# First expert layer of a decoder kernel: result rows scattered to token order by GpSimd with numbers carried along, loaded by SyncE, and five angle passes moved ahead of the groups

## The chip, the cores and the metric

One core of one Trainium2 chip runs the whole kernel in one launch. The metric is device time in microseconds (us): the median of several runs. Engines are named as in the profile: PE is TensorE (PEld its weight loads), DVE is VectorE, ACT is ScalarE, POOL is GpSimd, SP is SyncE.

## The reference

The reference is a two-layer decoder over 2048 tokens of width 256 (16 row blocks of 128). The part that matters is the first layer's expert feed-forward:

```
sel  = top_k(sigmoid(x @ gate.T) + bias, 2)          # 2 of 8 experts for each token
xq   = mxfp8_qdq(routed tokens * weight)             # blocks of 32 share a power-of-two scale
h    = silu(xq @ w1.T) * (xq @ w3.T);  hq = mxfp8_qdq(h)
y    = hq @ w2.T                                     # in expert order
out  = silu(x @ sw1.T) * (x @ sw3.T) @ sw2.T + y[first copy of the token] + y[second copy]
x    = layernorm(x + out)
```

The second layer's cross attention needs cosines and sines of position times frequency. Their angles are prepared inside this stage, by eight passes over 128x2048 values.

## The kernel before

The function `sparse_mx_stage` holds the stage. Every token is copied for its two experts, and the 4096 copies get places in a buffer in DRAM (`xbuf`) sorted by expert: 40 tiles of 128 rows, unused rows being zero. Each engine has its own program, in order; semaphores tie them.

**Quantise.** For eight pairs of row blocks, ACT scales the tokens (`weighted`), DVE quantises 128x1024 values with a chain of nine instructions (`quantise`, lines 869 to 885, 1234, 1235), and POOL issues four indirect DMAs for each pair (line 1325), one for 128 copies, that scatter rows of 256 bf16 values into `xbuf` by the indices `slot_u`. Between them the shared expert's first eight blocks run on PE (`shared_up` L1012, `shared_transposed` L1018, `shared_down` L1025), with DVE's multiply (L1242) and its add into the accumulator `acc`, stored in `xT` (L1246).

**Groups.** Ten groups of four tiles. SP loads 512 rows into `xs` (L989) once all scatters have landed; PE transposes them (L1045), ACT copies (L1142), PE multiplies by the tile's expert (L1053), ACT takes the silu (L1147), DVE multiplies (L1258) and quantises: its instructions for one group are four multiplies, the limits of the block scales (L869 to 872), the clip of the group before (L884, L885), and the rounding of this one (L878, L879, L1271). POOL has one subtraction of 128x1024 values for each group (L1332), which starts when L1271 is done and which the clip one period later waits for. PE transposes and multiplies by the second matrix (L1063, L1072), ACT copies the result to `ysb` (L1157), and SP stores it to `ybuf` in DRAM in expert order (L992). The groups 4 to 7 are a loop with register operands; the others are written out.

**Tail.** When all stores have landed, POOL gathers for each of 16 blocks the two result rows of each token (two indirect DMAs, L1340), four blocks ahead. DVE goes through `for r in range(FIRST, NB)`: the multiply of shared block r (L1242), one of the eight angle passes (L1183 to 1196), the add of shared block r-1 (L1246), and then for two blocks `combine` (two adds of gathered rows, L1280, and the statistics, L154 to 157) and `normalise` (L1286). The latter needs a reciprocal root from POOL (L1349), and in POOL's program the gathers for block b+4 stand behind the root of block b and ahead of that of b+1. ACT turns the angles into sines (L1114, L1115) at its end. All engines meet at a barrier before the next stage.

`Chain.link` makes DVE wait until its own last instruction is done.

Of the kernel before, what the change touches and what calls it, by code (L numbers as in the profile page):

```python
# [14 lines left out]
P = 128  # L15
NB = 16
# [874 lines left out]
def sparse_mx_stage(nc, g, w, th, q, w13q, w2q, pos_dram, cos_t, sin_t, zeroed, xbuf, ybuf, ahead):  # L891
# [9 lines left out]
    FIRST, DEPTH = 8, 4  # L901
# [3 lines left out]
    with ExitStack() as ctx:  # L905
# [12 lines left out]
        xq = sb("xq", [P, NB, K, D], BF16)  # L918
# [7 lines left out]
            ("xs", [P, T, D]), ("xeT", [P, T, KC, P]), ("hq", [P, T, F]), ("hqT", [P, T, F // P, P])))  # L926
# [5 lines left out]
        got = [sb(f"got{i}", [P, K, D]) for i in range(DEPTH)]  # L932
# [16 lines left out]
            sem("up_done"), sem("ssilu"), sem("sh_ready"), sem("sT_done"), sem("sT_in"), sem("sy_done"), sem("acc_ready"))  # L949
        xs_in, y_stored = [sem(f"xs_in{u}") for u in range(2)], [sem(f"y_stored{u}") for u in range(2)]  # L950
# [23 lines left out]
        with nc.Block() as block:  # L974
            @block.sync
            def _(sp):
                w.fetch(sp)
                sp.dma_start(pos[:], pos_dram).then_inc(angles_in, 16)
                sp.dma_start(freq[:], g["freq_dram"]).then_inc(angles_in, 16)
                for loads in ahead:  # L980
                    loads.fetch(sp)
                sp.wait_ge(scattered, 16 * K * NB)

                def period(j, u, has):
                    k = 2 * j + u
                    if has(0):
                        if not isinstance(k, int) or k >= 2:
                            sp.wait_ge(xe_done, k - 1)
                        sp.dma_start(xs[u][:], xbuf[bass.ds(k * T * P, T * P), :].rearrange("(t p) d -> p t d", p=P)).then_inc(xs_in[u], 16)  # L989
                    if has(-3):  # L990
                        sp.wait_ge(y_in, 2 * (k - 2))
                        sp.dma_start(ybuf[bass.ds((k - 3) * T * P, T * P), :].rearrange("(t p) d -> p t d", p=P),  # L992
                                     ysb[1 - u][:]).then_inc(y_stored[1 - u], 16)

                groups(period, sp, 0, 3)
# [108 lines left out]
            def _(act):  # L1104
# [31 lines left out]
                def period(j, u, has):  # L1136
                    k = 2 * j + u
                    if has(1):
                        act.wait_ge(xe_done, k + 2)
                        if has(-1):  # L1140
                            act.wait_ge(h_done, T * k)
                        nc.scalar.copy(xeT[1 - u].rearrange("p t c s -> p (t c) s"), ps_x[:]).then_inc(xe_in, 1)  # L1142
                        for t in range(T):
                            act.wait_ge(h_done, T * (k + 1) + t + 1)
                            if has(0):
                                act.wait_ge(h_ready, T * k + t + 1)
                            nc.scalar.activation(sl[t][:], ps_h[t][:, 0:F], ACT.Silu).then_inc(silu_ready, 1)  # L1147
                    if has(-1):
                        act.wait_ge(qh_done, k)
                        if has(-3):  # L1150
                            act.wait_ge(y_done, 2 * (k - 2))
                        nc.scalar.copy(hqT[1 - u].rearrange("p t c s -> p (t c) s"), ps_q[:]).then_inc(qh_in, 1)
                        for i in range(2):
                            act.wait_ge(y_done, 2 * (k - 1) + i + 1)
                            if i == 0 and has(-3):
                                act.wait_ge(y_stored[1 - u], 16 * (j + (u - 1) // 2))
                            nc.scalar.copy(ysb[1 - u][:, 2 * i:2 * i + 2, :], ps_y[i]).then_inc(y_in, 1)  # L1157
# [17 lines left out]
            def _(dve):  # L1175
# [51 lines left out]
                def quantise(i):  # L1227
                    v, m = (a.rearrange("p r k (n j) -> p (r k n) j", j=MXBL) for a in (xv[i % 2], xm))
                    q = xq[:, QROWS * i:QROWS * i + QROWS].rearrange("p r k (n j) -> p (r k n) j", j=MXBL)
# [6 lines left out]
                    mx_clip(nc, cx.link, q, v, xmost[:, :]).then_inc(xq_ready, 1)  # L1236
                    cx.end()
# [38 lines left out]
                def combine(b):  # L1276
                    dve.wait_ge(acc_ready, b + 1)
                    dve.wait_ge(got_in[b % DEPTH], 16 * K * (b // DEPTH + 1))
# [39 lines left out]
            def _(pool):  # L1318
                pool.wait_ge(slots_ready, 1)
                pool.wait_ge(zeroed.sem, zeroed.total)  # L1320
                for b in range(NB):
# [6 lines left out]
                def period(j, u, has):  # L1328
                    k = 2 * j + u
                    if has(0):  # L1330
                        pool.wait_ge(hm_ready, k + 1)
                        nc.gpsimd.tensor_tensor(hv[u][:], hv[u][:], hm[u][:], ALU.subtract).then_inc(hr_ready, 1)  # L1332

                groups(period, pool, 0, 0)

                def gather(b):
                    if b >= DEPTH:
                        pool.wait_ge(sums, K * (b - DEPTH + 1))
                    for k in range(K):
                        nc.gpsimd.indirect_dma_start(got[b % DEPTH][:, k, :], None, ybuf,  # L1340
                                                     bass.IndirectOffsetOnAxis(ap=slot_u[:, k, b:b + 1], axis=0)).then_inc(got_in[b % DEPTH], 16)

                for u in range(2):
                    pool.wait_ge(y_stored[u], 16 * (G // 2))
                for b in range(DEPTH):
                    gather(b)
# [874 lines left out]
def build(nc, t, out):  # L2221
    with ExitStack() as ctx:
        g = {}
        sb = lambda n, s, dt=F32: ctx.enter_context(nc.sbuf_tensor(n, s, dt))
        for n, s in (("X", [P, NB, D]), ("ident", [P, P]), ("half", [P, 2]), ("causal", [P, P]), ("mhalf", [P, 1]), ("iota", [P, NH]),
                     ("tri", [P, P]), ("number", [P, TILES]), ("zero", [P, 4 * D])):
            g[n] = sb(n, s)
        for n in ("ident_b", "tri_b", "ones_b"):
# [7 lines left out]
        scratch = {n: nc.dram_tensor(n, (rows * P, D), dt, kind="Internal").ap() for n, rows, dt in (  # L2236
            ("mx_in", MXTILES, BF16), ("mx_out", MXTILES, F32), ("moe_in", TILES + 1, F32), ("moe_out", TILES, F32))}
        zero_mx = ZeroRows(nc, ctx, "mx", scratch["mx_in"], g["zero"][:].bitcast(BF16), MXTILES // 8)
        zero_moe = ZeroRows(nc, ctx, "moe", scratch["moe_in"], g["zero"][:], (TILES + 1) // 4)
# [53 lines left out]
        sparse_mx_stage(nc, g, w_mx, th, mxq, w13q, w2q, t["pos"], cos_t, sin_t, zero_mx, scratch["mx_in"], scratch["mx_out"], ahead=[w_a1])  # L2293
# [85 lines left out]
```

## Time and profile before

| | us |
|---|---|
| median of 3 runs (2047.46 to 2048.21) | 2048.04 |
| the profiled execution | 2044.33 |
| its span, first to last instruction | 2042.2 |
| groups, first multiply of DVE to last copy of ACT | 517.0 to 613.3 |
| tail, to the end of the last normalisation | 613.3 to 680.5 |
| next stage's first load | 686.8 |

Times inside the profile count from the start of the span. A row of the timeline gives start, duration, engine, line, operation, output<-input, and in brackets how long the engine had been idle before and what it waited for. The stage takes some 270 us of the 2042; the other stages are not touched by the change.

### The profile page before, as it was taken

How to read it: one execution, taken by the hardware profiler on the slowest of the kernel's cores; microseconds unless marked ns; L12 is line 12 of the kernel's file. 1: busy time of each engine (PE TensorE's matmuls, PEld its weight loads, DVE VectorE, ACT ScalarE, POOL GpSimd, SP SyncE). 2: the span in 40 equal slices, each digit the busy share in tenths (PEclk: the TensorE clock that was granted, in tenths of full speed). 3: DMA queues.
4: the chain of work that ended last, by engine and by line, in shares of the span. 5: the costliest groups of instructions: out<-in, count | busy, mean ns of one | idle time of the engine just before them, and what ended most of it. 6: DMA issues, size and time to landing. Idle time of an engine off the chain costs nothing. (4 is left out here: it accounts for less than half of the span.)

```text
span 2042.2 us, 29827 instructions
## 1 busy us (share of the span) xinstructions
PE 1653.7 (81%) x8294; PEld 1092.3 (53%) x8294; DVE 1185.5 (58%) x2772; ACT 882.0 (43%) x2794; POOL 675.0 (33%) x662
## 2 busy tenths in 40 slices
PE   4878789644556488879999999999998787999965
PEld 3555544432333366646666666666665654777743
DVE  2888658678887455546666566665665321333255
ACT  3665610141441378735555455555455222333311
POOL 0333256124227210143434344434342075000174
PEclk9988889576877699979999999999999788999988
DMA  3111710010222000200000000000010522333332
GB/s 104 42 39 39 304 52 0 1 50 28 68 78 75 29 13 10 114 13 7 7 5 5 5 8 8 5 5 5 8 47 0 170 94 96 104 104 104 93 105 81
DMA packets 68154, 108.53 MB, mean 53 GB/s; under 512 B 9723, under 2 KB 55323, under 8 KB 67355
## 3 DMA queue, kind: packets, MB, share of 16 engines
q1 hardware_dynamic: 58371, 83.23, 12.2%
q0 software_dynamic: 8704, 23.08, 3.6%
q10 hardware_dynamic: 1008, 1.31, 0.2%
q8 instruction: 39, 0.64, 0.1%
q14 instruction: 32, 0.26, 0.0%
HBM read 59.99 MB, written 41.31 MB: 50 GB/s over the span
## 5 line engine op out<-in xcount | busy, mean ns | idle before, releaser
L1594 ACT ACTIVATE x_prob<-x_s,x_nb,x_rs 128x256 f32<-128x256 f32 x256 | 142.5, 562 | 183.5 <-DVE x_nb L1703 183.2
L510 ACT ACTIVATE a_prob<-a_ps_s,a_nmax 128x128 f32<-128x128 f32 x512 | 180.9, 399 | 17.9 <-DVE a_nmax L601 17.9
L2203 POOL DMA_INDIRECT m_got<-moe_out,m_slot_u x64 | 61.5, 961 | 237.6 <-DMA moe_out<-m_ysb 210.9
L1504 PE MATMUL x_s<-x_kT,x_qT 128*128 128x256 f32 x512 | 134.4, 386 | 0.0
L1761 POOL TENSOR_TENSOR xT<-x_own,x_other 128x512 f32<-128x512 f32 x64 | 81.0, 1265 | 161.2 <-DVE x_other L1646 136.1
L1522 PE MATMUL x_o<-x_pT,x_v 128*128 128x512 f32 x256 | 123.4, 605 | 6.3 <-ACT x_pT L1602 6.3
L1453 PE MATMUL x_F<-w_x_wq,x_xT 128*128 128x512 f32 x256 | 121.9, 599 | 7.1 <-ACT x_kT L1585 7.1
L1928 PE MATMUL m_bank<-mxq,xT 128*128 128x352 f32 x256 | 97.4, 512 | 31.6 <-DVE m_hs L2121 31.1
L510 ACT ACTIVATION_READ_ACCUMULATOR a_prob<-a_ps_s,a_nmax 128x1 f32 x512 | 122.3, 239 | 0.0
L1530 PE MATMUL x_p<-w_x_wo,xT 128*128 128x256 f32 x512 | 113.2, 379 | 0.0
L2135 DVE TENSOR_TENSOR m_h<-m_bank,m_sl 128x176 f32<-128x176 f32 x79 | 27.0, 342 | 142.5 <-ACT m_sl L2081 142.5
L1982 PE MATMUL m_bank<-w_ex_gu,m_xTt 128*128 x316 | 109.6, 470 | 0.0
L1530 PEld LDWEIGHTS x_p<-w_x_wo,xT 128*128 128x128 f32 x512 | 96.1, 190 | 12.9 <-issue 0.5
L1707 DVE RECIPROCAL x_rsum<-x_sums 128x2 f32<-128x2 f32 x128 | 21.2, 166 | 129.3 <-ACT x_prob L1594 129.3
L1504 PEld LDWEIGHTS x_s<-x_kT,x_qT 128*128 128x128 f32 x512 | 90.5, 195 | 8.0
L1701 DVE TENSOR_REDUCE x_mx<-x_s 128x2 f32<-128x512 f32 x128 | 87.6, 684 | 11.2 <-PE x_s L1504 7.4
L1711 DVE TENSOR_SCALAR x_prob<-x_prob,x_rsum 128x256 f32<-128x256 f32 x256 | 90.1, 393 | 4.5
L1515 PEld LDWEIGHTS x_p<-ident,x_prob 128*128 128x128 f32 x512 | 62.5, 142 | 47.7 <-issue 42.0
L2045 ACT ACTIVATE m_sls<-m_bank 128x176 f32<-128x176 f32 x64 | 20.3, 317 | 143.1 <-PE m_bank L1928 143.1
L1991 PE MATMUL m_bank<-w_ex_down,m_hT 88*128 x316 | 81.3, 379 | 0.5 <-ACT m_hT L2076 0.5
L2196 POOL DMA_INDIRECT moe_in<-X,m_slot_u x64 | 62.5, 977 | 57.6 <-DVE m_slot_u L230 38.4
L1515 PE MATMUL x_p<-ident,x_prob 128*128 128x128 f32 x512 | 78.0, 275 | 4.2 <-DVE x_prob L1711 4.2
(320 smaller groups left out, 4018.2 us busy)
## 6 DMA issues: line engine op xcount, KB each, us to landing
moe_in<-zero SPq DMA_DIRECT2D x20, 512.0 KB, 13.9
m_xs<-moe_in SPq DMA_DIRECT2D x79, 128.0 KB, 2.0
moe_out<-m_ysb SPq DMA_DIRECT2D x79, 128.0 KB, 1.7
a_wv<-in_L_ffn_mxw SPq DMA_DIRECT2D x12, 512.0 KB, 3.7
w_ex_gu<-in_L_ffn_expert_gu SPq DMA_DIRECT2D x1, 5632.0 KB
mx_out<-mx_ysb SPq DMA_DIRECT2D x10, 512.0 KB, 3.2
a_xs<-X SPq DMA_DIRECT2D x32, 128.0 KB, 2.9
w_ex_down<-in_L_ffn_expert_down SPq DMA_DIRECT2D x1, 2816.0 KB
```

Of the source, the lines that this page charges most:

```text
L510: m = nc.scalar.activation(prob[:, h, :], ps_s[:, bank, at, :], ACT.Exp, bias=nmax[:, bank, at:at + 1], accum_out=sums[u][:, h:h + 1])
L1453: m = nc.tensor.matmul(F[bank].rearrange("p r d -> p (r d)"), x[:, kc, :], w[:, kc, :], start=kc == 0, stop=kc == KC - 1)
L1504: m = nc.tensor.matmul(ps_s[i % 2][:, e, :], qT[u][:, h // REP, h % REP, :], kT[u][:, h // REP].rearrange("p t s -> p (t s)"), start=True, ...
L1515: m = nc.tensor.transpose(ps_p[:, kt, e, :], prob[i % 2][:, e, kt * P:(kt + 1) * P], ident[:])
L1522: m = nc.tensor.matmul(ps_o.rearrange("p r d -> p (r d)"), v[u][:, kt, j * HD:(j + 1) * HD], pT[j % 2][:, kt].rearrange("p r s -> p (r s)" ...
L1530: m = nc.tensor.matmul(ps_y, oT[:, h, :], wo[:, h, :], start=h == 0, stop=h == H - 1)
L1594: m = nc.scalar.activation(prob[i % 2][:, e, :], ps_s[i % 2][:, e, :], ACT.Exp, bias=nb[:, h:h + 1], scale=rs[u][:, h:h + 1], accum_out=su ...
L1701: nc.vector.tensor_reduce(mx[:, hs], ps_s[i % 2][:], AX.X, ALU.max).then_inc(S["max_ready"], 1)
L1711: m = nc.vector.tensor_scalar(prob[i % 2][:, e, :], prob[i % 2][:, e, :], rsum[:, h:h + 1], None, ALU.mult)
L1928: m = nc.tensor.matmul(ps_h[e % 2], xT[:, r, kc, :], wsg[:, kc, e, :], start=kc == 0, stop=kc == KC - 1)
L1982: m = nc.tensor.matmul(ps_h[u], xTt[u][:, kc, :], weg[:, kc, bass.ds(e, 1), :].rearrange("p a f -> p (a f)"), start=kc == 0, stop=kc == KC ...
L1991: m = nc.tensor.matmul(ps_y[u], hT[u][:, i, :], wed[:, bass.ds(e, 1), i, :].rearrange("p a d -> p (a d)"), start=i == 0, stop=i == 1)
```

## The change

Each row in `xbuf` gets two more bf16 columns, which hold one 32-bit number: where the row's result belongs in token order. A constant table of these numbers is loaded (`marks`), and POOL copies it into the quantised rows before the first scatter. In each group DVE takes the number from the loaded rows, with a maximum against a spare place for unused rows (128x4 values), into `place_u`, and POOL, behind its subtraction, scatters the results of the group before by four indirect DMAs of 128 rows. SP's stores of results are gone. `ybuf` is longer, its last 4096 rows being in token order, and SP loads them with one plain DMA of 256 KB a block, eight blocks ahead, into memory that `hv` and `hm` no longer need. POOL's gathers in the tail are gone. Five of the eight angle passes stand in front of the groups on DVE, and the other three in the first three rounds of the tail.

```diff
+MXW = D + 2
+MXSPARE = MXTILES * P
...
-    FIRST, DEPTH = 8, 4
+    FIRST, DEPTH, GAP = 8, 8, 5
...
-        xq = sb("xq", [P, NB, K, D], BF16)
+        xq = sb("xq", [P, NB, K, MXW], BF16)
...
-        got = [sb(f"got{i}", [P, K, D]) for i in range(DEPTH)]
+        got = [a[:, K * i:K * (i + 1), :] for a in hv + hm for i in range(T // K)]
...
@@ block.sync
+                sp.dma_start(marks[:], marks_dram).then_inc(marks_in, 16)
...
-                    if has(-3):
-                        sp.wait_ge(y_in, 2 * (k - 2))
-                        sp.dma_start(ybuf[...], ysb[1 - u][:]).then_inc(y_stored[1 - u], 16)
-                groups(period, sp, 0, 3)
+                    if not isinstance(k, int) or k >= 2:
+                        sp.wait_ge(xe_done, k - 1)
+                        sp.wait_ge(place_ready, k - 1)
+                    sp.dma_start(xs[u][:], xbuf[...]).then_inc(xs_in[u], 16)
+                def values(b):
+                    sp.dma_start(got[b % DEPTH][:], ybuf[MXSPARE + b * P * K:MXSPARE + (b + 1) * P * K, :]...).then_inc(got_in[b % DEPTH], 16)
+                groups(period, sp, 0, 0)
+                for u in range(2):
+                    sp.wait_ge(y_stored[u], 16 * T * (G // 2))
+                for b in range(NB):
+                    if b >= DEPTH:
+                        sp.wait_ge(sums, K * (b - DEPTH + 1))
+                    values(b)
@@ block.vector, period of a group
+                        dve.wait_ge(marks_in, 16)
+                        dve.wait_ge(xs_in[u], 16 * j + 16)
+                        nc.vector.tensor_tensor(place_u[:, bass.ds(k * T, T)].unsqueeze(2), xs[u][:, :, D:MXW].bitcast(F32),
+                                                spare[:, bass.ds(k * T, T)].unsqueeze(2), ALU.max).then_inc(place_ready, 1)
...
+                for i in range(GAP):
+                    angles(i)
                 groups(period, dve, 0, 1)
...
-                    angles(r - FIRST)
+                    if r - FIRST + GAP < 8:
+                        angles(r - FIRST + GAP)
@@ block.gpsimd
+                nc.gpsimd.tensor_copy(xq[:, :, :, D:MXW].bitcast(F32), place.unsqueeze(3)).then_inc(marked, 1)
...
-                groups(period, pool, 0, 0)
-                def gather(b):
-                    ...
+                for k in range(G + 1):
+                    if k < G:
+                        pool.wait_ge(hm_ready, k + 1)
+                        nc.gpsimd.tensor_tensor(hv[k % 2][:], hv[k % 2][:], hm[k % 2][:], ALU.subtract).then_inc(hr_ready, 1)
+                    if k:
+                        pool.wait_ge(place_ready, k)
+                        for t in range(T):
+                            if t % 2 == 0:
+                                pool.wait_ge(y_in, 2 * (k - 1) + t // 2 + 1)
+                            n = T * (k - 1) + t
+                            nc.gpsimd.indirect_dma_start(ybuf, bass.IndirectOffsetOnAxis(ap=place_u[:, n:n + 1], axis=0),
+                                                         ysb[1 - k % 2][:, t, :], None).then_inc(y_stored[1 - k % 2], 16)
                 for b in range(NB):
                     pool.wait_ge(ve_ready, b + 1)
                     nc.gpsimd.tensor_tensor(rstd[:, b:b + 1], ve[:, b:b + 1], g["mhalf"][:, 0:1], ALU.pow).then_inc(rstd_ready, 1)
-                    if b + DEPTH < NB:
-                        gather(b + DEPTH)
```

## Rows read from the trace of the kernel before

**Rows 1.** Busy time by stretch: us, then PE, PEld, DVE, ACT, POOL, clock, DMA.

```profile
517.00:613.00 96.00, 53.02 (x310) 30.08 (x309) 85.43 (x130) 44.97 (x78) 23.54 (x10) 0.77 0.23 69
623.40:680.50 57.10, 26.54 (x54) 12.75 (x52) 47.04 (x115) 7.90 (x13) 45.74 (x45) 0.66 0.24 69
```

**Rows 2.** The second group's start in the timeline, and DVE's smallest instructions there by group.

```profile
533.40 1.41 DVE L1258 TENSOR_TENSOR mx_hv<-mx_bank,mx_sl 128x256 f32<-128x256 f32 x4
533.56 2.35 POOL L1332 TENSOR_TENSOR mx_hv<-mx_hv,mx_hm 128x1024 f32<-128x1024 f32 x1 [6.38 <-DVE mx_hv L1271]
...
L870 DVE TENSOR_SCALAR mx_amax<-mx_amax 128x32 int32<-128x32 int32 x9 | 1.6, 181 | 0.3
```

**Rows 3.** Timeline between the last scatter of tokens and the first group.

```profile
507.84 0.96 POOL L1325 DMA_INDIRECT mx_in<-mx_xq,mx_slot_u  x1 [0.30 <-issue]
510.09 9.61 SPq L989 DMA_DIRECT2D mx_xs<-mx_in  x4
...
513.25 1.01 PE L1045 MATMUL mx_half<-ident_b,mx_xs 128*128 128x128 bf16 x8 [6.94 <-DMA mx_xs<-mx_in]
...
517.00 0.42 DVE L1258 TENSOR_TENSOR mx_hv<-mx_bank,mx_sl 128x256 f32<-128x256 f32 x1 [10.24 <-ACT mx_sl L1147]
```

**Rows 4.** Timeline of the tail's start, POOL and DVE.

```profile
616.24 2.29 DVE L1186 TENSOR_TENSOR sin_t<-mx_posf,mx_freq 128x2048 f32<-128x2048 f32 x1
...
617.05 3.19 POOL L1340 DMA_INDIRECT mx_got<-mx_out,mx_slot_u  x1 [11.07 <-DMA mx_out<-mx_ysb]
...
618.91 1.22 DVE L1188 TENSOR_SCALAR cos_t<-sin_t 128x2048 f32<-128x2048 f32 x1
...
623.43 0.88 DVE L1280 TENSOR_TENSOR xT<-xT,mx_got 128x256 f32<-128x256 f32 x2 [2.85 <-DMA mx_got<-mx_out,mx_slot_u]
```

**Rows 5.** Timeline of one round of the tail with an angle pass.

```profile
644.81 0.41 DVE L1242 TENSOR_TENSOR mx_sh<-mx_bank,mx_sls 128x256 f32<-128x256 f32 x1
645.14 2.27 DVE L1192 SCALAR_TENSOR_TENSOR sin_t<-cos_t,sin_t 128x2048 f32<-128x2048 f32 x1
...
645.86 2.39 POOL L1340 DMA_INDIRECT mx_got<-mx_out,mx_slot_u  x1 [0.30 <-issue]
...
652.60 0.41 DVE L1242 TENSOR_TENSOR mx_sh<-mx_bank,mx_sls 128x256 f32<-128x256 f32 x1
```

**Rows 6.** DVE's instructions in the tail by group: count, busy us, mean ns, idle before.

```profile
L1286 DVE TENSOR_SCALAR X<-xT,mx_mv,mx_rstd 128x256 f32<-128x256 f32 x16 | 6.8, 428 | 5.2 <-POOL mx_rstd L1349 5.2
L1192 DVE SCALAR_TENSOR_TENSOR sin_t<-cos_t,sin_t 128x2048 f32<-128x2048 f32 x3 | 6.8, 2275 | 0.0
...
L1190 DVE TENSOR_SCALAR cos_t<-cos_t 128x2048 f32<-128x2048 f32 x1 | 1.4, 1446 | 0.0
```

**Rows 7.** Timeline while DVE quantises tokens: POOL's DMAs and DVE beside them.

```profile
441.60 0.96 POOL L1325 DMA_INDIRECT mx_in<-mx_xq,mx_slot_u  x1 [0.30 <-issue]
441.75 1.23 DVE L1234 TENSOR_TENSOR mx_hv<-mx_hv,mx_hm 128x1024 f32<-128x1024 f32 x1
...
448.28 0.96 POOL L1325 DMA_INDIRECT mx_in<-mx_xq,mx_slot_u  x1 [0.30 <-issue]
...
448.88 0.34 DVE L872 TENSOR_SCALAR mx_xleast<-mx_amax 128x32 f32<-128x32 f32 x1
```

**Rows 8.** PE's shared blocks in the tail, at a fast and a slow stretch.

```profile
616.71 0.38 PE L1018 MATMUL mx_bank<-ident,mx_sh 128*128 128x128 f32 x2
617.61 1.13 PE L1025 MATMUL mx_bank<-w_mx_sw,mx_shT 128*128 128x256 f32 x4 [0.52 <-ACT mx_shT L1125]
...
655.82 2.04 PE L1025 MATMUL mx_bank<-w_mx_sw,mx_shT 128*128 128x256 f32 x4 [2.31 <-DVE xT L1246]
657.65 3.62 PE L1012 MATMUL mx_bank<-w_mx_sw,xT 128*128 128x512 f32 x4
```

**Rows 9.** Timeline in a later stage: a POOL instruction and a small one of DVE.

```profile
934.02 1.04 POOL L1780 TENSOR_TENSOR x_kr<-x_kr,x_rk 128x512 f32<-128x512 f32 x1
...
934.63 0.45 DVE L1703 SCALAR_TENSOR_TENSOR x_nb<-x_mx,x_rs 128x2 f32<-128x2 f32 x1
```

More of the change, by code:

```diff
@@ L917, in sparse_mx_stage @@
         expert, slot_u = order.expert, order.slot_u
-        xq = sb("xq", [P, NB, K, D], BF16)
+        xq = sb("xq", [P, NB, K, MXW], BF16)
+        marks, place_u = sb("marks", [P, NB * K + MXTILES]), sb("place_u", [P, MXTILES], U32)
+        place, spare = marks[:, 0:NB * K].rearrange("p (b k) -> p b k", k=K), marks[:, NB * K:]
         HF, N = RHD // 2, NB * 2
@@ L985, in period @@
                     k = 2 * j + u
[L986 to L989, printed above, removed]
-                    if has(-3):
-                        sp.wait_ge(y_in, 2 * (k - 2))
-                        sp.dma_start(ybuf[bass.ds((k - 3) * T * P, T * P), :].rearrange("(t p) d -> p t d", p=P),
-                                     ysb[1 - u][:]).then_inc(y_stored[1 - u], 16)
-                groups(period, sp, 0, 3)
+                    if not isinstance(k, int) or k >= 2:
+                        sp.wait_ge(xe_done, k - 1)
+                        sp.wait_ge(place_ready, k - 1)
+                    sp.dma_start(xs[u][:], xbuf[bass.ds(k * T * P, T * P), :].rearrange("(t p) d -> p t d", p=P)).then_inc(xs_in[u], 16)
+                def values(b):
+                    sp.dma_start(got[b % DEPTH][:], ybuf[MXSPARE + b * P * K:MXSPARE + (b + 1) * P * K, :].rearrange(
+                        "(p k) d -> p k d", k=K)).then_inc(got_in[b % DEPTH], 16)
+                groups(period, sp, 0, 0)
[5 more added lines that the diff above has]
+                    values(b)
             @block.tensor
@@ L1228, in quantise @@
                     v, m = (a.rearrange("p r k (n j) -> p (r k n) j", j=MXBL) for a in (xv[i % 2], xm))
-                    q = xq[:, QROWS * i:QROWS * i + QROWS].rearrange("p r k (n j) -> p (r k n) j", j=MXBL)
+                    most = xmost.rearrange("p (a n) -> p a n", n=D // MXBL).unsqueeze(3).to_broadcast([P, QROWS * K, D // MXBL, MXBL])
                     cx.start(i)
@@ L1235, in quantise @@
                     cx.link(nc.vector.tensor_tensor(v, v, m, ALU.subtract))
-                    mx_clip(nc, cx.link, q, v, xmost[:, :]).then_inc(xq_ready, 1)
+                    cx.link(nc.vector.tensor_tensor(v, v, bcast(xmost[:, :], MXBL), ALU.min))
+                    nc.vector.scalar_tensor_tensor(xq[:, QROWS * i:QROWS * i + QROWS, :, 0:D].rearrange("p r k (n j) -> p (r k) n j", j=MXBL), most, -1.0,
+                                                   xv[i % 2].rearrange("p r k (n j) -> p (r k) n j", j=MXBL), ALU.mult, ALU.max).then_inc(xq_ready, 1)
                     cx.end()
@@ L2235, in build @@
         g["xT"], th = sb("xT", [P, NB, KC, P]), sb("th", [P, NB, MXE])
-        scratch = {n: nc.dram_tensor(n, (rows * P, D), dt, kind="Internal").ap() for n, rows, dt in (
-            ("mx_in", MXTILES, BF16), ("mx_out", MXTILES, F32), ("moe_in", TILES + 1, F32), ("moe_out", TILES, F32))}
+        scratch = {n: nc.dram_tensor(n, (rows * P, width), dt, kind="Internal").ap() for n, rows, width, dt in (
+            ("mx_in", MXTILES, MXW, BF16), ("mx_out", MXTILES + MXK * NB, D, F32), ("moe_in", TILES + 1, D, F32), ("moe_out", TILES, D, F32))}
         zero_mx = ZeroRows(nc, ctx, "mx", scratch["mx_in"], g["zero"][:].bitcast(BF16), MXTILES // 8)
-        zero_moe = ZeroRows(nc, ctx, "moe", scratch["moe_in"], g["zero"][:], (TILES + 1) // 4)
+        zero_moe = ZeroRows(nc, ctx, "moe", scratch["moe_in"], g["zero"][:, 0:4 * D], (TILES + 1) // 4)
         with ExitStack() as part:
@@ L2292, in build @@
         w2q = first.enter_context(nc.sbuf_tensor("w2q", [P, 8, KC, D], BF16))
-        sparse_mx_stage(nc, g, w_mx, th, mxq, w13q, w2q, t["pos"], cos_t, sin_t, zero_mx, scratch["mx_in"], scratch["mx_out"], ahead=[w_a1])
+        sparse_mx_stage(nc, g, w_mx, th, mxq, w13q, w2q, t["pos"], cos_t, sin_t, t["c_mxmarks"], zero_mx, scratch["mx_in"], scratch["mx_out"], ahead=[w_a1])
         first.close()
```

28 lines of the change are left out of this document (10 added, 18 removed).

## The prediction

> **What bounds the kernel now.** I read the stretches first, then the timeline at their edges, then the groups of instructions. In both stretches that the change touches, DVE is the busiest engine: 85.4 of 96.0 us in the groups and 47.0 of 57.1 us in the tail, against 53.0 and 26.5 us for PE [rows 1]. The groups follow each other every 8.73 us: POOL's subtraction, one for each, takes 2.35 and has stood idle for 6.38 before, and DVE's next four multiplies have begun 0.16 us ahead of it [rows 2]. So whatever is added to DVE's program there is paid ten times. Between the two stretches that DVE fills, it has two holes. One lies ahead of the groups: DVE stands for 10.24 us, until 517.00, while the last scatter (507.84 to 508.80), SP's load (510.09) and PE's transposes (513.25) run one after another [rows 3]. The other is the wait for gathered rows, 2.85 us up to 623.43 [rows 4]. In the tail itself a round takes 7.79 us, from the multiply at 644.81 to that at 652.60, and 2.27 of it is an angle pass [rows 5]. Besides, DVE stands for 5.2 us in all ahead of its 16 normalisations, waiting for POOL's root [rows 6], because POOL issues gathers between the roots.
>
> **The change, part by part.** The sum is made against the profiled execution, 2044.33 us; its span is 2042.2, and 2.1 lie around it. The median of the runs, 2048.04, stands 3.71 above it, and I put the same difference on both.
>
> *The tail gets shorter.* The tail after the first combined row holds the passes of six rounds: three at 2.275, two at 1.446 (the second is L1194, of the same kind) and a last at 2.27 [rows 6], 12.0 us. After the change one of them remains there, 2.3, since the three late passes stand in the first three rounds and the first two of these come before the combining. 9.7 us go. Of the 5.2 us of waits for the root all go but the last, about 0.5, because nothing stands behind that one to hide it: POOL has no gather left between the roots. 4.7 go. Together 14.4 us, if nothing else becomes late in a round.
>
> *What is late next in a round.* Without pass and wait a round of DVE is 7.79 - 2.3 - 0.5 = 5.0 us. PE needs for a shared block its down and up products and the transposes with ACT's copy behind them. At the slow stretch the first two take from 655.82 to 661.27, 5.45 us; transposes and copy take 0.9 at the fast stretch (616.71 to 617.61) and an estimated 1.25 at the slow one [rows 8]. That makes 6.7 us a round at the clock's lower level and about half of it at the upper one. A single slow round hides, since DVE adds a block's product only one round later; I take 0.2 for each of five rounds, 1.0 us, between 0 and 5 x 1.7 = 8.5.
>
> *When the combining starts.* The last result is copied at 613.3, its first half an estimated 0.9 earlier. POOL then issues four scatters, 0.96 + 0.30 each [rows 3], so the fourth starts at 612.4 + 3 x 1.26 = 616.2. It meets the pass that now stands in the first round, from about 616.1 (the first pass stood there from 616.24 [rows 4]). A gather that began inside such a pass took 2.39 and ended 0.84 after the pass [rows 5]; so the scatter ends at about 616.1 + 2.3 + 0.8 = 619.2, lands 1.3 later (as 508.80 to 510.09 [rows 3]), and the load takes 3.2 as the first one of tokens did (510.09 to 513.25): 623.7 against 623.43 [rows 4], 0.3 later. If the pass does not hold it, 621.7, 1.7 earlier. I take 0.3, by the row that holds. SP's later loads run ahead, eight blocks deep, and SP has nothing else behind them; POOL's own queue behind the scatters is the roots, which nobody wants before 623.
>
> *Five passes in front.* They take 0.2 + 2.29 + 1.22 + 1.45 + 2 x 2.27 = 9.7 us and fit into the hole of 10.24 with 0.2 for the new maximum [rows 3, 4, 6]. By themselves they cost nothing. But the last scatter of tokens starts at 507.84, inside the first long pass (506.9 to 509.2). In rows 4 the DMA that began inside the same pass took 3.19 us and ended 0.1 after the scalar pass that followed. Placed here, that gives 509.2 + 1.3 + 0.1 = 510.6 in place of 508.80: SP's load, PE and the first group, hence all groups, come 1.8 us later. The ends are 0 (not held) and 3.3 (the second scalar pass, 1.45, holds it too). I take 1.8, the row that is nearest.
>
> The Trainium skill (SBUF — State Buffer, Who interferes with whom) says of DMAs issued by GpSimd that a DVE copy or scalar pass in a two-port mode stalls them and a tensor_tensor does not. By it the last scatter of tokens would be over at 508.80 and this term 0; the 3.19 and 2.39 us [rows 4, 5], one under a tensor_tensor and one under a two-input pass, speak against it.
>
> *In the groups.* DVE's new maximum over 128x4 is nearest to the 128x32 instruction at 0.18 [rows 2]; with its gap 0.2, nine times, 1.8 us (the tenth lies in the hole). Four of these groups are in the loop and its operands are addressed by registers, which no row shows: 0 to 0.5 each, I take 0.3, 1.2 us. POOL's scatters now run during DVE's block scales; beside such a DMA a 128x32 pass took 0.34 in place of some 0.17 [rows 7, 2], 1.5 us in nine groups. Together 4.5 us, between 1.5 and 7. POOL itself has 2.35 + 4 x 1.26 = 7.4 us a group, under 8.9, so it hides. The wait for the loaded rows costs nothing: SP, with its stores gone, loads a group more than a period ahead. The two added columns, the table of numbers and POOL's copy of it lie ahead of the first scatter, beside other work: 0. ACT's wait for `ysb` now ends a scatter later, but has most of a period to spare: 0.
>
> Sum: -14.4 + 1.0 + 0.3 + 1.8 + 4.5 = **-6.8 us**, 2037.5 in the profiled execution's terms, 2041.2 against the median.
>
> **The rivals.** *The front and the last scatter are not held.* Then 1.8 and 2.0 us come back: -10.6, 2037.4. For it: a scatter issued while DVE was quantising took 0.96 although a pass of 1.23 began 0.15 us after it [rows 7]. Against: rows 4 and 5. *PE becomes the bound of the tail.* If it stays at the lower level through the last five rounds, 6.7 in place of 5.0 each: 8.5 in place of 1.0, +0.7, 2048.7. For it: the mean clock of 0.66 there [rows 1]; against: with fewer pauses PE should be more like in the tail's first blocks, which ran at the fast durations [rows 8]. *POOL becomes the bound of the groups*, the one that ends slower: its place is the four scatters between two subtractions, its price what exceeds the period. It decides from (8.9 - 2.35) / 4 = 1.64 us an issue, gap included. Two of four held like 2.39 + 0.30 [rows 5] make 2.35 + 2 x 1.26 + 2 x 2.69 = 10.3 a group, 1.4 x 9 = 12.6 more: +5.8, 2053.8. For it: DVE has hardly a pause there; against: its passes are 1.2, not 2.3 us long. *The maximum waits for POOL's subtraction.* In a later stage a 128x2 instruction with two inputs in SBUF began at 934.63 and ended at 935.08, just behind POOL's that ran until 935.06 [rows 9]. The maximum is of this kind and must begin in the 0.16 us that DVE has ahead of the subtraction [rows 2]; where register work makes it miss, some 2.3 us a group are lost. In all nine that is +20.7 - 1.8: +12.1, 2060.1; in the four of the loop alone +2.4. *The loads do not run ahead*, so the change does not do what it says: 16 x 3.2 = 51.2 us against a tail of 42.7, +1.7, 2049.7.
>
> The Trainium skill (SBUF — State Buffer, SBUF: two separate sides) calls the port pair that DVE and GpSimd share an exclusive lock, for which the later one waits a whole instruction. That speaks against the new maximum; rows 9 agree (1.04 us of POOL, waited out).
>
> **How the numbers follow.** The forecast has a chance of 0.50, not held 0.15, PE 0.12, POOL 0.08, the maximum 0.06, loads 0.04, others 0.05. About 0.2% of the time, 4.1 us, is what a measurement of this kernel can tell from no change. Faster by more: most of the forecast, the not-held case and a part of the rest, 0.66; within 0.2%: PE, loads and the forecast's upper edge, 0.20; slower: POOL and the maximum, 0.14. The low end has front and last scatter not held, 1.5 in the groups and no loss to PE: -14.4 - 1.7 + 1.5 = -14.6; I cut it at 2034.5. The high end reaches over PE's case to 2048.8; the cases of POOL and the maximum stay out.
>
> **What would show it.** Right: the first multiply of the groups at about 518.8; a period of 8.9 to 9.3; no more than 1.3 us for most scatters; the first combine near 630, with the shifts; rounds of about 5 us without a pass and no wait for the root but the last. It would be wrong if subtractions of POOL start late behind scatters, if the maximum lasts over 0.5, or if PE is the releaser of DVE's multiplies (L1242) in the tail.

## The result, and the profile after

The kernel became faster, by more than was forecast: median 2030.91 us (four runs, 2027.20 to 2033.09) against 2047.75, ratio 0.9918 with the interval 0.9903 to 0.9933. Two later comparisons with the same two kernels gave 0.9936 (0.9921 to 0.9952) and 0.9925 (0.9899 to 0.9952). The forecast was 2041.2, the range 2034.5 to 2048.8: the time lies below it. The profiled execution after took 2030.25 us, its span is 2028.5.

First the two stretches of [rows 1], in the kernel after, and the tail from its first combined row to its end. The columns are the same: us, then PE, PEld, DVE, ACT, POOL, clock, DMA share, GB/s.

```profile
517.00:613.00 96.00, 52.09 (x303) 30.29 (x306) 85.29 (x137) 44.45 (x76) 68.14 (x47) 0.73 0.22 69
623.40:680.50 57.10, 24.79 (x75) 14.43 (x74) 38.29 (x117) 8.65 (x16) 10.45 (x16) 0.73 0.22 72
623.76:664.60 40.84, 19.29 (x52) 9.92 (x52) 36.24 (x110) 7.67 (x13) 10.45 (x16) 0.80 0.29 91
```

POOL's work has moved from the tail (45.7 to 10.5 us) into the groups (23.5 to 68.1), while DVE's share of the groups stands still: 85.4 and 85.3. The second stretch now reaches into the next stage, since the tail ends at 664.60; in the tail alone the granted clock is 0.80 in the mean.

The timeline ahead of the groups answers to [rows 3]; all of this stage is about 3.2 us earlier than before (more on that below).

```profile
504.68 2.73 POOL L1351 DMA_INDIRECT mx_in<-mx_xq,mx_slot_u  x1 [0.30 <-issue]
506.07 1.23 DVE L1202 TENSOR_SCALAR cos_t<-sin_t 128x2048 f32<-128x2048 f32 x1
...
508.74 0.94 SPq L997 DMA_DIRECT2D mx_xs<-mx_in  x2
...
513.25 0.16 DVE L1272 TENSOR_TENSOR mx_place_u<-mx_xs,mx_marks 128x4 uint32<-128x4 f32 x1
515.30 0.42 DVE L1278 TENSOR_TENSOR mx_hv<-mx_bank,mx_sl 128x256 f32<-128x256 f32 x1 [1.89 <-ACT mx_sl L1161]
```

The last scatter of tokens is held, 2.73 us for 0.96 before, and ends 0.11 behind the first scalar pass (506.07 + 1.23 = 507.30). One group in the timeline, DVE and POOL alone, for [rows 2]:

```profile
530.90 1.23 DVE L1291 TENSOR_TENSOR mx_hv<-mx_hv,mx_hm 128x1024 f32<-128x1024 f32 x1
532.04 0.16 DVE L1272 TENSOR_TENSOR mx_place_u<-mx_xs,mx_marks 128x4 uint32<-128x4 f32 x1
532.11 1.41 DVE L1278 TENSOR_TENSOR mx_hv<-mx_bank,mx_sl 128x256 f32<-128x256 f32 x4
532.20 2.35 POOL L1357 TENSOR_TENSOR mx_hv<-mx_hv,mx_hm 128x1024 f32<-128x1024 f32 x1 [6.45 <-DVE mx_hv L1291]
...
535.12 0.18 DVE L872 TENSOR_SCALAR mx_hleast<-mx_amax 128x32 f32<-128x32 f32 x1
535.33 1.22 DVE L884 TENSOR_TENSOR mx_hv<-mx_hv,mx_hmost 128x1024 f32<-128x1024 f32 x1
536.00 1.39 POOL L1364 DMA_INDIRECT mx_out<-mx_ysb,mx_place_u  x1 [0.30 <-issue]
...
541.02 2.35 POOL L1357 TENSOR_TENSOR mx_hv<-mx_hv,mx_hm 128x1024 f32<-128x1024 f32 x1 [0.51 <-DVE mx_hv L1291]
```

The period is 541.02 - 532.20 = 8.82 us, for 8.73 before. The maximum lasts 0.16, but the multiplies follow it by 0.07: its end lies beside their start. POOL now has 0.51 us to spare where it had 6.38. The start of the tail, for [rows 4]:

```profile
611.11 0.58 ACT L1171 COPY mx_ysb<-mx_bank 128x512 f32<-128x512 f32 x1 [1.21 <-PE mx_bank L1086]
...
612.45 0.96 POOL L1364 DMA_INDIRECT mx_out<-mx_ysb,mx_place_u  x1 [1.29 <-ACT mx_ysb L1171]
...
615.54 2.28 DVE L1206 SCALAR_TENSOR_TENSOR sin_t<-cos_t,sin_t 128x2048 f32<-128x2048 f32 x1
616.24 3.30 POOL L1364 DMA_INDIRECT mx_out<-mx_ysb,mx_place_u  x1 [0.30 <-issue]
...
618.20 1.22 DVE L1208 TENSOR_SCALAR sin_t<-sin_t 128x2048 f32<-128x2048 f32 x1
...
621.03 1.76 SPq L1000 DMA_DIRECT2D mx_hv<-mx_out  x4
...
623.76 0.43 DVE L1300 TENSOR_TENSOR xT<-xT,mx_hv 128x256 f32<-128x256 f32 x1 [3.89 <-DMA mx_hv<-mx_out]
```

The first of the last four scatters starts 0.76 us behind the end of the copy that it waits for (611.11 + 0.58 = 611.69). The last one is held by the pass in which it begins and by the scalar pass behind it, to 619.54; SP's loads and the first sum wait for it. Then the rounds, for [rows 5], with PE beside DVE, and DVE's groups of the tail for [rows 6]:

```profile
634.91 0.42 DVE L1258 TENSOR_TENSOR mx_sh<-mx_bank,mx_sls 128x256 f32<-128x256 f32 x1
635.25 0.41 DVE L1262 TENSOR_TENSOR xT<-mx_bank,X 128x256 f32<-128x256 f32 x1
...
639.76 0.42 DVE L1258 TENSOR_TENSOR mx_sh<-mx_bank,mx_sls 128x256 f32<-128x256 f32 x1
...
640.24 0.44 PE L1032 MATMUL mx_bank<-ident,mx_sh 128*128 128x128 f32 x2 [1.10 <-DVE mx_sh L1258]
```

```profile
L1306 DVE TENSOR_SCALAR X<-xT,mx_mv,mx_rstd 128x256 f32<-128x256 f32 x16 | 6.5, 405 | 0.4 <-POOL mx_rstd L1369 0.4
...
L1210 DVE SCALAR_TENSOR_TENSOR cos_t<-sin_t 128x2048 f32<-128x2048 f32 x1 | 2.3, 2282 | 0.0
```

A round takes 639.76 - 634.91 = 4.85 us, for 7.79. DVE waits for no product of PE; it is PE that waits, 1.10 us a round, for DVE. The 5.2 us of waits for the root are down to 0.4.

To compare executions that arrive at the stage at different times, I cut the stage into four stretches at five points of DVE's and POOL's timelines: the end of the last quantising pass (500.61 us after, 503.78 before), the first multiply, the start of POOL's last subtraction, the first combining sum, and the end of the last normalisation (664.60 and 680.45). Each number in this table is the difference of two times in a timeline; the last column is the median of all runs of that kernel. One run of the kernel before, 6944.30 us in the slow state, is left out.

| kernel | to first multiply | to last subtraction | to first sum | tail | together | median, runs |
|---|---|---|---|---|---|---|
| before | 13.22 | 86.64 | 19.79 | 57.02 | 176.7 | 2046.1, 78 |
| passes in front alone | 14.78 | 86.80 | 19.96 | 50.11 | 171.7 | 2042.4, 12 |
| scatters and loads alone | 12.99 | 87.18 | 18.57 | 50.25 | 169.0 | 2037.5, 6 |
| after | 14.69 | 87.61 | 20.85 | 40.84 | 164.0 | 2031.3, 12 |
| maximum behind the multiplies | 15.06 | 95.89 | 21.64 | 40.78 | 173.4 | 2042.4, 10 |
| two powers more on POOL | 14.86 | 97.97 | 20.79 | 40.80 | 174.4 | 2045.4, 10 |
| six passes in front | 15.03 | 87.50 | 19.30 | 38.60 | 160.4 | 2028.6, 8 |
| first pass early, last two late | 14.49 | 87.56 | 18.47 | 38.75 | 159.3 | 2032.3, 8 |

The change takes 12.7 us out of the stage: +1.5, +1.0, +1.1 and -16.2.

### The profile page after: what moved, and what is told of

Read it like the earlier page. It is cut to its first block and busy times, and to the rows that moved or that the text cites. A ratio compares the mean times of both kernels' runs of the same rounds, so it can differ in the third digit from the quotient of the medians.

```text
span 2028.5 us, 29845 instructions
## 1 busy us (share of the span) xinstructions
PE 1642.0 (81%) x8274; PEld 1088.7 (54%) x8294; DVE 1185.7 (58%) x2782; ACT 881.8 (43%) x2794; POOL 687.2 (34%) x671
## 5 line engine op out<-in xcount | busy, mean ns | idle before, releaser
L1719 DVE TENSOR_REDUCE x_mx<-x_s 128x2 f32<-128x512 f32 x128 | 87.6, 684 | 12.7 <-PE x_s L1522 9.0
```

## The experiments

**The two kernels again, unchanged**, to see what repeats.

> The kernel before once more, unchanged, to see what two profiled executions of one program differ by. Theory (the rest of the gain, 16.8 us between the medians against 12.7 us in the stage, lies in stages that the change does not touch and comes from the level of PE's clock there): inside the stage, from the last scatter of tokens to the last normalisation, within 0.5 us of 172.6 us; ahead of it and behind it differences of up to 4 us, each at a place where the granted clock differs. Rival (the change reaches into the other stages by itself): the stretch ahead of the stage as in the first profile of the kernel before, within 0.5 us, and 3.2 us longer than in the changed kernel.

> The changed kernel once more, unchanged. Theory (clock luck outside the stage): the stretch from the last scatter of tokens to the last normalisation again 159.9 us within 0.5; the stretches outside differ from the first profile by up to 4 us. Rival (a lasting effect on other stages): outside the stage the same times as in the first profile of the changed kernel, within 0.5 us.

Measured: ratios 1.0005 (0.9995 to 1.0016) and 0.9936. Stage: 176.5 and 164.2 us, as in the first executions to 0.2. What did not repeat is the place of the stage: quantising ended at 504.9 and 499.9.

**One part alone.** The change can be had in halves: five passes in front of the groups of the kernel before, and the changed kernel with no pass in front.

```diff
 # passes in front alone: the kernel before with
+                for i in range(GAP):
+                    angles(i)
                 groups(period, dve, 0, 1)
-                    angles(r - FIRST)
+                    if r - FIRST + GAP < 8:
+                        angles(r - FIRST + GAP)
 # scatters and loads alone: the kernel after with
-    FIRST, DEPTH, GAP = 8, 8, 5
+    FIRST, DEPTH, GAP = 8, 8, 0
```

> The kernel before with one part of the change: five angle passes in front of the groups; results are still stored by SP and gathered by POOL. Theory (the parts help each other, since POOL's gathers and roots take 4 x 1.26 + 2 x 0.6 = 6.2 us a round and set the round once DVE needs only 5.0): last scatter of tokens held to about 2.7 us, first multiply 1.5 us later, five rounds of about 6.3 us in the tail, together 4 to 6 us faster than before. Rival (the passes are worth their own length): rounds of 5.0 to 5.5 us, 8 to 10 us faster.

> The changed kernel with its other part alone: scatters in the groups and SyncE's loads, but no pass in front, all eight in the tail as before. Theory: last scatter of tokens 0.96 us and first multiply not late; groups 0.6 us longer in all; rounds with a long pass 7.2 us, since the waits for the root are gone and the passes stay; together 4 to 6 us faster than before, and the two parts alone add up to some 3 us less than both. Rival (what I predicted for the groups, 4.5 us of cost, is right and the tail gives more): groups 4 us longer, rounds under 6.5 us.

Measured: 0.9988 (0.9976 to 1.0) and 0.9958 (0.9943 to 0.9974); in the stage -5.0 and -7.7 us. These add up to the 12.7 of the whole change, where some 3 us less were expected. But the stretches do not add up: neither half shortens the tail by more than 6.9 us, their sum is 13.7, and the whole gives 16.2. The passes alone, POOL in the timeline of the tail:

```profile
643.08 0.58 POOL L1352 TENSOR_TENSOR mx_rstd<-mx_ve,mhalf 128x1 f32<-128x1 f32 x1
643.83 0.99 POOL L1343 DMA_INDIRECT mx_got<-mx_out,mx_slot_u  x1 [0.17 <-issue]
645.13 0.95 POOL L1343 DMA_INDIRECT mx_got<-mx_out,mx_slot_u  x1 [0.30 <-issue]
646.10 0.58 POOL L1352 TENSOR_TENSOR mx_rstd<-mx_ve,mhalf 128x1 f32<-128x1 f32 x1
```

Here POOL waits for nobody: a root and two gathers take 646.10 - 643.08 = 3.02 us a block, 6.03 a round, and that is the round. With the passes gone, POOL's gathers are the bound, and DVE's waits for the root grow from 5.2 to 6.7 us. In the other half a round is 7.17 us, that is 4.85 and a pass of 2.28. So in the tail the two halves help each other, by 2.5 us: the loads take POOL out of the way of the passes' gain. About as much is lost again at its start, which is 0.2 us longer with the passes alone and 1.2 shorter with the loads alone, but 1.1 longer with both: only then is the last scatter of results held.

The second half also settles the hold. With no pass in front, POOL's last scatters, of tokens and of results, are:

```profile
510.32 0.96 POOL L1351 DMA_INDIRECT mx_in<-mx_xq,mx_slot_u  x1 [0.30 <-issue]
...
619.81 0.96 POOL L1364 DMA_INDIRECT mx_out<-mx_ysb,mx_place_u  x1 [0.30 <-issue]
...
620.05 2.29 DVE L1200 TENSOR_TENSOR sin_t<-mx_posf,mx_freq 128x2048 f32<-128x2048 f32 x1
```

0.96 us each, where the passes beside them make 2.73 and 3.30. Behind the quantising the first multiply then comes 1.7 us sooner, and behind the last subtraction the first sum 2.3 us sooner, than after the whole change. The last scatter of results began here 0.24 us ahead of its round's pass, not inside it as after the whole change.

**What the new maximum costs, and why so little.** It is moved behind the four multiplies, where POOL's subtraction has begun.

```diff
-                        nc.vector.tensor_tensor(place_u[...], xs[u][:, :, D:MXW]..., spare[...], ALU.max).then_inc(place_ready, 1)
                         ...
                         for t in range(T):
                             ...
+                        nc.vector.tensor_tensor(place_u[...], xs[u][:, :, D:MXW]..., spare[...], ALU.max).then_inc(place_ready, 1)
                         dve.wait_ge(h_ready, T * k + T)
```

> The maximum that unpacks the numbers is moved behind the four multiplies of its group; nothing else changes. In the changed kernel it starts 0.17 us before GpSimd's subtraction and the period is 8.82 us. Theory A (it costs 0.08 us because of its place; a maximum that starts inside the subtraction waits the subtraction out): the multiplies still end about 1.5 us after they start, 1.6 us into the period; the subtraction started 0.1 us after the multiplies' start and takes 2.35 us, so the maximum ends about 0.9 us later than it could, shows 0.9 to 1.1 us instead of 0.16, and the period grows by 0.8 to 1.1 us: 9.6 to 9.9 us, the kernel 7 to 10 us longer than the changed one, about 2039 us. Theory B (both run beside each other): period 8.8 to 8.9, the kernel within 1.5 us of the changed one, 2031 us.

Measured: the period is 9.74, as theory A has it, and the stage 9.4 us longer. The median, 2042.39 us, is 11.1 above that of the changed kernel, a little more than the 7 to 10 of theory A. DVE and POOL in the timeline:

```profile
547.53 2.35 POOL L1357 TENSOR_TENSOR mx_hv<-mx_hv,mx_hm 128x1024 f32<-128x1024 f32 x1 [2.37 <-DVE mx_hv L1291]
...
548.69 1.21 DVE L1277 TENSOR_TENSOR mx_place_u<-mx_xs,mx_marks 128x4 uint32<-128x4 f32 x1
549.82 1.21 DVE L869 TENSOR_REDUCE mx_amax<-mx_hv 128x32 f32<-128x1024 f32 x1
550.04 0.98 POOL L1364 DMA_INDIRECT mx_out<-mx_ysb,mx_place_u  x1 [0.16 <-DVE mx_place_u L1277]
```

The maximum lasts 1.21 us and ends at 549.90, 0.02 behind the subtraction (549.88). The rival of the prediction in which it waits is therefore a true mechanism; in the changed kernel it is avoided by 0.16 us of lead in each of the groups, the loop's too.

**How near POOL is to binding the groups.** Two powers, whose results nobody uses, are added behind each subtraction.

```diff
                         nc.gpsimd.tensor_tensor(hv[k % 2][:], hv[k % 2][:], hm[k % 2][:], ALU.subtract).then_inc(hr_ready, 1)
+                        for i in range(2):
+                            nc.gpsimd.tensor_tensor(pad[:, 2 * k + i:2 * k + i + 1], den[:, 0:1], g["mhalf"][:, 0:1], ALU.pow)
```

> Two small powers are put on GpSimd behind each group's subtraction (about 0.65 us each, as the roots of the tail, with 0.1 us around each). Theory A (GpSimd has 0.51 us to spare in a period of 8.82 us): 1.3 to 1.5 us more work makes the period 9.6 to 9.9 us, GpSimd's idle time before its subtraction falls to below 0.1 us, and the kernel is 7 to 10 us longer than the changed one, about 2039 us. Theory B (the 0.51 us is only where GpSimd happens to stand, and the scatters that VectorE's passes hold now, 1.39 and 1.56 us, fall elsewhere and shrink): period 8.8 to 9.2 us, the kernel 0 to 3 us longer.

Measured: 2045.42 us, 14.1 above the changed kernel, where theory A has 7 to 10; 10.4 of it are in the stage. The nine periods are 9.99 us in the mean, most of them 9.4 or 10.5. DVE and POOL in the timeline:

```profile
555.96 0.96 POOL L1367 DMA_INDIRECT mx_out<-mx_ysb,mx_place_u  x1 [0.30 <-ACT mx_ysb L1172]
556.95 2.35 POOL L1358 TENSOR_TENSOR mx_hv<-mx_hv,mx_hm 128x1024 f32<-128x1024 f32 x1
...
557.50 1.85 DVE L870 TENSOR_SCALAR mx_amax<-mx_amax 128x32 int32<-128x32 int32 x1
...
559.25 1.09 POOL L1360 TENSOR_TENSOR mx_pad<-mx_den,mhalf 128x1 f32<-128x1 f32 x2
```

POOL's subtraction starts 0.03 us behind its last scatter, and 2.1 us behind the end of the rounding that it needs: POOL is the bound now. In the periods of 9.4 us the two powers take 1.09; less the margin of 0.51 that is 0.58, and these periods are 0.55 longer than 8.82. So the margin was about what it looked like. In the periods of 10.5 the two powers take 2.13; why is not shown. DVE's 128x32 pass takes 1.85 instead of 0.18 here, but it is not the powers that it waits for: it ends 0.05 us behind the subtraction (557.50 + 1.85 = 559.35, 556.95 + 2.35 = 559.30).

**Better places for the passes.** Six in front; or the first one where DVE waits for the ranks, some 80 us earlier, with five in front and the last two in the second round.

```diff
 # six in front
-    FIRST, DEPTH, GAP = 8, 8, 5
+    FIRST, DEPTH, GAP = 8, 8, 6
 # first early, last two late, besides GAP = 6
+                angles(0)
                 dve.wait_ge(rank_done, 1)
...
-                for i in range(GAP):
+                for i in range(1, GAP):
...
-                    if r - FIRST + GAP < 8:
-                        angles(r - FIRST + GAP)
+                    if r == FIRST + 1:
+                        for i in range(GAP, 8):
+                            angles(i)
```

> Six passes in front instead of five; the seventh pass then stands in the first round and the eighth, the two-input one of 2.28 us, moves from the third round into the second, where VectorE waits 3.9 us for the first load anyway. Theory A (a pass on VectorE in the tail costs its own time, beside the wait for the first load it costs nothing, but it holds GpSimd's last scatter): the tail from the first combining sum to the last normalisation falls from 40.84 to 38.5 us; the sixth pass in front shifts the first multiply by 1.2 to 2.3 us unless it hides under the wait for the first up-projection (1.89 us idle now): by 0.4 us; the last result scatter stays held by the pass beside it, 2 to 3.3 us. In all 1.5 to 3 us shorter than the changed kernel. Theory B (the tail is bound by TensorE as soon as VectorE's passes are gone): rounds stay at 4.85 us and the tail does not fall below 40 us.

> The first angle pass (2.29 us, two inputs) moves to VectorE's wait for the ranks, early in the stage, where it waits 2.59 us; passes 2 to 6 stand in front of the groups, and the last two both in the second round of the tail, beside the wait for the first load. Theory A (a two-input pass or a fast single-input one holds the scatter that GpSimd then issues): the last result scatter takes 0.96 us instead of 3.30, the first combining sum comes 1 to 2.3 us earlier after the last subtraction (20.9 us now); the tail falls by 2.3 us to 38.5 us; in front the last token scatter is held by 0.3 to 1.5 us instead of 1.77. In all 3.5 to 6 us shorter than the changed kernel, about 2026.5 us. Theory B (the first load is late for another reason, and the scatter's length only shows a wait that would be there anyway): the first combining sum stays at 20.5 to 21 us after the last subtraction, in all 2 to 3 us shorter.

Measured: 0.9915 (0.9895 to 0.9935) and 0.9942 (0.9925 to 0.996); in the stage 3.6 and 4.7 us less than after. The tail loses 2.1 to 2.2, as it should, and the first sum comes earlier by what the last scatter is no longer held. POOL and DVE in the timeline, six in front:

```profile
621.67 1.73 POOL L1364 DMA_INDIRECT mx_out<-mx_ysb,mx_place_u  x1 [0.30 <-issue]
...
622.07 1.22 DVE L1208 TENSOR_SCALAR sin_t<-sin_t 128x2048 f32<-128x2048 f32 x1
```

The kernel with the first pass early:

```profile
511.12 1.23 DVE L1204 TENSOR_SCALAR cos_t<-cos_t 128x2048 f32<-128x2048 f32 x1
...
511.51 1.66 POOL L1353 DMA_INDIRECT mx_in<-mx_xq,mx_slot_u  x1 [0.30 <-issue]
...
622.36 0.96 POOL L1366 DMA_INDIRECT mx_out<-mx_ysb,mx_place_u  x1 [0.30 <-issue]
...
627.49 0.88 DVE L1301 TENSOR_TENSOR xT<-xT,mx_hv 128x256 f32<-128x256 f32 x2 [0.27 <-DMA mx_hv<-mx_out]
```

In the first the hold falls on the scatter before the last (1.73); in the second no result scatter is held, the wait for the first load is 0.27 us for 3.89, and the first sum comes 18.5 us behind the last subtraction for 20.9. The second kernel's time did not follow its stage: 2032.74 us in four runs, in the profiled one of which quantising ended at 506.97. That asks what lies outside the stage.

**Is the place of the stage a matter of the program or of the execution?** Four kernels once more, unchanged.

> The changed kernel once more, unchanged. So far its quantising ended at 500.6 and 499.9 us, that of the eight other profiled runs at 503.8 to 507.0, with the same work ahead of it. Theory A (where TensorE's granted clock stands in the first layer's attention is a draw of the single execution): it may end anywhere from 499 to 508 us, and the stretch from there to the last normalisation is 164.0 us, to 0.4. Theory B (it belongs to the program): it ends at 499.5 to 501 us again, and the time is 2029 to 2032 us again.

> The kernel with the first pass early and the last two in the second round, unchanged. Theory A (draw): quantising ends anywhere from 499 to 508 us (506.97 in the first run), the stretch from there to the last normalisation is 159.3 us, to 0.4, and the time falls with the early end, to 2026 us where it ends at 500. Theory B (program): it ends at 507 us again, and the time is 2032 to 2033 us again.

> The kernel with six passes in front, unchanged; its four times were 2023.85 to 2032.65 us, and the profiled one the longest, with the quantising's end at 507.0 us. Theory A (draw): the end lies anywhere from 499 to 508 us, the stretch from there to the last normalisation is 160.4 us, to 0.4, and the time is long where the end is late. Theory B (program): 507 us again.

> The kernel before, unchanged; its quantising ended at 503.8 and 504.9 us, its stretch from there to the last normalisation took 176.7 and 176.5 us. Theory A (draw): the end lies anywhere from 499 to 508 us, the stretch takes 176.5 us, to 0.4. Theory B (program): the end lies at 503.5 to 505.5 us again.

Measured: 2032.20, 2029.69, 2028.25 and 2047.57 us; stage 164.0, 159.5, 160.4 and 176.6; end of quantising 506.2, 505.0, 505.4 and 500.5. The kernel after, at 500 twice, is now at 506, the kernel before, at 504 to 505 twice, at 500.5: it belongs to the execution. (The rounds of runs were on three chips; but the ten runs of the kernel before on the last of these, 2040.33 to 2049.30 us, differ by 9 among themselves.) Most of it is seen in the first layer's attention, which no kernel here changes. The same products in the timeline of the third execution of the kernel before, and its busy times from 240 to 280 us (columns as above):

```profile
242.89 1.13 PE L441 MATMUL a_ps_o<-w_a_wo,a_oT 128*128 128x256 f32 x4
```

```profile
240.00:280.00 40.00, 26.08 (x161) 16.13 (x161) 11.80 (x31) 16.55 (x68) 10.34 (x9) 0.79 0.59 239
```

And of the kernel after, the same two views:

```profile
244.62 2.08 PE L441 MATMUL a_ps_o<-w_a_wo,a_oT 128*128 128x256 f32 x4
```

```profile
240.00:280.00 40.00, 25.24 (x150) 15.70 (x150) 11.51 (x30) 17.54 (x75) 8.56 (x9) 0.67 0.66 268
```

Four products take 1.13 us at the clock's upper level (2.4 GHz) and 2.08 at the lower one (1.2 GHz); the granted clock is 0.79 and 0.67 in the mean. In the second of these two executions the same instructions of DVE come 1.3 us later than in the first at 236 us, 5.8 later at 264, and quantising ends 5.6 later. So most of the difference arises in this stretch. Why the clock stands lower there in one execution than in another is not shown.

## Why the prediction was wrong

The direction and nearly all mechanisms hold; two terms of the sum were mis-sized, the groups by 3.5 us and the tail by 2.8, and a part of the miss lies outside the stage. The forecast was 10.3 us too slow. In the stage it has -6.8 and the runs show -12.7, so 5.9 us are here. Term by term:

- **Five passes in front, +1.8: +1.5** (1.5 to 1.7 in three executions). The hold is as worked out from [rows 3, 4]: inside the first pass, over the first scalar pass, and free 0.11 us behind it. The rival without a hold fell with the half that has no pass in front (0.96 us).
- **In the groups, +4.5: +1.0** (0.8 in the other two pairs of executions). This step failed. The maximum was put at 0.2 a group, from an instruction's duration and its gap; it costs 0.07 to 0.08, because the multiplies start while it ends. The register operands were put at 0.3 in each of four groups: the loop's periods are longer by the same 0.08 as the others. The slow-down of the small passes beside POOL's DMAs, 0.17 in nine groups, did not come: L872 takes 0.17 to 0.18, for 0.17 before. Three allowances for things that no row of the groups showed, each counted on the costly side.
- **Start of the combining, +0.3: +1.1.** The last scatter began 13.3 us behind the last subtraction, not 12.6. The first half of ACT's last copy ended 8.8 us behind the subtraction, as estimated, but POOL's first scatter started 0.76 us later than that end, for which the sum allows nothing; what it waits for in this time is not shown (0.75 or 0.76 in nine of the ten executions with these scatters). Besides, the last one was held over the scalar pass as well, to 3.30 us.
- **The tail, -14.4 + 1.0: -16.2.** The passes gave the 9.7 us of the sum and the waits for the root 4.8 for 4.7. The 1.0 us for a late PE is not there: PE waits 1.10 us a round for DVE. The granted clock was 0.80 in the tail, and in four of the six down products there, those of L1039, it stood at the upper level (1.13 us); so what PE would cost at the lower level all through is not shown. Besides, DVE's second wait for rows in the tail is gone (0.65), the normalisations take 405 ns for 428 (0.4), and the rest, some 0.7, lies in instructions that follow each other more closely.

The rival of POOL as the bound had its mechanism right and its price too high: scatters that begin inside DVE's passes take 1.39 and 1.55 us, not 2.39, since the passes are half as long, and POOL needs 8.3 of 8.82 us. One more scatter held like these, by 0.6 us, would have decided it. The maximum that waits was avoided by 0.16 us, as the move shows. SP's loads run ahead, so that rival is out too.

**Outside the stage** the forecast had one term: the 3.71 us by which the median stood above the profiled execution, put on both kernels. After the change the two are only 0.66 apart, so some 3 us of the miss are this term's. The profiled execution after also reached the stage 3.2 us earlier, which is a draw and no effect of the change, and 0.4 lie around the span (2.1 to 2.2 us before, 1.7 to 1.8 after). Against that, 2.1 are given back behind the stage: between the end of the last normalisation and the end of the span the kernel before needs 1361.1 to 1361.8 us, the kernel after 1363.5 to 1363.9, in three executions each. Most of it is at one place, the end of the second layer's cross attention. The third execution of before, then of after, in the timeline:

```profile
1567.60 1.98 PE L1522 MATMUL x_o<-x_pT,x_v 128*128 128x512 f32 x4 [3.06 <-ACT x_pT L1602]
```

```profile
1558.78 3.78 PE L1540 MATMUL x_o<-x_pT,x_v 128*128 128x512 f32 x4 [3.05 <-ACT x_pT L1620]
```

After the same wait the products run at the lower level. From their start to that of the next four, the kernel after takes 8.90, 8.82 and 8.88 us in its three executions, the kernel before 7.66, 5.98 and 5.97. The whole stretch behind the stage follows these products in all 14 profiled executions: it is 1363.4 to 1366.4 us in the six where they took 3.78, one of them with the passes alone, and 1359.9 to 1361.9 in the eight where they took 1.98 or 3.0, among them the second executions of the two new places for the passes. So it isn't a constant loss of a shorter stage; whether the kernel after meets the lower level here more often, as in three of three, or by chance, stays open. By profiles the span should thus have shrunk by 12.7 - 2.1 = 10.6 us, and two executions that reach the stage together agree: 2041.09 us (quantising ended at 500.5) and 2030.25 (at 500.6), 10.8 apart. The means of all runs, 2045.5 and 2031.1, are 14.4 apart. The 3.8 us between are of the size of a draw ahead of the stage (6 us in a single execution), but with 12 runs of the kernel after and no profile of each, whether it is only that stays open.

The Trainium skill (SBUF — State Buffer, Who interferes with whom) has scalar passes in a two-port mode stall a DMA issued by GpSimd, and tensor_tensor not. The first agrees: 3.30, 2.73 and 1.73 us, each ending 0.11 to 0.12 behind a scalar pass (the one of 1.66 us, which began inside such a pass, ends 0.82 behind it). The second does not, and the measurement decides: the scatter at 536.00 began inside a tensor_tensor (L884, to 536.55), took 1.39 and ended 0.84 behind it. The same section has a DVE instruction with two inputs in SBUF contend with a GpSimd instruction that reads SBUF; an indirect scatter reads its indices there, which would explain a wait at its start and none later. That is argued from the rows, not shown.

## What to carry to other kernels

Look for what is next on the other engine before pricing the removal of work from the busy one: here five passes of 9.7 us, moved by themselves, shortened the tail by only 6.9, because POOL's gathers at 3.02 us a block stood right behind DVE. For small instructions added to a full engine use the spacing at which neighbours start, not durations, and give no allowance to a slow-down that no row of that stretch shows. Compare stages between instructions that both kernels have: the stage repeated to 0.3 us where whole executions differed by 9.

## What the runs showed of the hardware that was not expected

- When a scatter is held follows a rule in the rows above: one that begins inside a long DVE pass ends 0.82 to 0.84 us behind that pass's end (1.39 and 1.66 us, and 2.39 in [rows 5]), even where another two-input pass follows at once (up to 0.92 where powers were added); if a scalar pass over 128x2048 stands next, it ends 0.11 to 0.12 behind that. A reduction does not hold it: the scatter at 550.04, with the maximum behind the multiplies, began inside one (549.82 to 551.03) and took 0.98.
- A POOL instruction can hold a DVE pass with one input as well: beside POOL's subtraction a 128x32 pass (L870) took 1.85 us instead of 0.18 and ended 0.05 behind it, while the reduction ahead of that pass, beside the same subtraction, took its usual 1.22.
- TensorE's granted clock stands at different levels in the same work of different executions (1.13 and 2.08 us for the same four products), in a stretch behind which two executions lay 5.8 us apart.
